# Two residual adapter layers on one core: a relay and a load of x moved, and the first weight rows landed and turned in two parts

**Profiler page.** How to read it: one execution, slowest core, us unless ns; L and a number is a source line. 1 busy time by engine, 2 the same in 40 slices (tenths; PEclk the granted TensorE clock), 3 DMA queues, 4 the chain that set the end, 5 groups by cost and what they waited for, 6 DMA issues and landing times.

```text
span 375.2 us, 5077 instructions
## 1 busy us (share of the span) xinstructions
PE 363.2 (97%) x1587; PEld 295.2 (79%) x1588; DVE 264.1 (70%) x324; ACT 169.3 (45%) x196; POOL 304.6 (81%) x136
## 2 busy tenths in 40 slices
PE   8699998799999999999999999999999999999996
PEld 4388886688888888888888888888888888888885
DVE  2587927879595977959596795959679595968911
ACT  3256325454453635445454634545454444545420
POOL 1189966699979988898879888899888898798880
PEclk9989999999999999999999999999999999999999
DMA  7999999999999999999999999999999999991111
GB/s 223 316 312 311 286 345 291 345 299 359 372 271 266 296 334 316 249 246 333 321 265 272 255 371 287 269 245 313 326 279 262 259 296 244 199 179 56 56 56 56
DMA packets 92034, 99.77 MB, mean 266 GB/s; under 512 B 4980, under 2 KB 85876, under 8 KB 92020
## 3 DMA queue, kind: packets, MB, share of 16 engines
q1 hardware_dynamic: 47650, 51.91, 51.2%
q10 hardware_dynamic: 44370, 47.72, 47.6%
HBM read 82.84 MB, written 8.39 MB: 243 GB/s over the span
## 4 chain that ended last, share of the span: by engine, by line
PE 86%; DMA 6%; POOL 2%; DVE 2%; issue 1%; ACT 1%; ACTq 1%; SPq 0%; POOLq 0%
PE acc L453 86%; DMA raw<-weights 3%; DMA blocks<-kept 3%; POOL w_lo L430 2%; DVE turned L242 1%; ACTq L153 1%; ACT w_hi L337 1%; DVE kept L279 0%; DMA held<-ids 0%; DVE turned L249 0%; DVE w_lo L256 0%; SPq L115 0%; ACT w_hi L341 0%; DVE a_lo L273 0%; SPq L128 0%
## 5 line engine op out<-in xcount | busy, mean ns | idle before, releaser
L430 POOL TENSOR_TENSOR w_lo<-turned,w_hi 128x1024 fp32r<-128x1024 f32 x126 | 300.8, 2410 | 43.0 <-ACT w_hi L337 43.0
L337 ACT CAST w_hi<-turned 128x1024 fp32r<-128x1024 f32 x126 | 132.9, 1055 | 166.6 <-PE acc L453 101.3
L453 PE MATMUL acc<-w_hi,a_hi 128*128 128x512 f32 x512 | 200.2, 391 | 7.2 <-POOL w_lo L430 3.7
L453 PE MATMUL acc<-w_lo,a_hi 128*128 128x512 f32 x512 | 199.8, 390 | 0.0
L453 PE MATMUL acc<-w_hi,a_lo 128*128 128x512 f32 x512 | 199.7, 390 | 0.0
L242 DVE STREAM_TRANSPOSE turned<-raw 128x1024 f32<-128x1024 f32 x126 | 149.2, 1213 | 1.6 <-POOL w_lo L430 1.0
L453 PEld LDWEIGHTS acc<-w_hi,a_hi 128*128 128x128 f32 x512 | 96.5, 188 | 28.6 <-POOL w_lo L430 4.5
L453 PEld LDWEIGHTS acc<-w_hi,a_lo 128*128 128x128 f32 x512 | 96.5, 189 | 20.1
L453 PEld LDWEIGHTS acc<-w_lo,a_hi 128*128 128x128 f32 x512 | 96.6, 189 | 19.9
L279 DVE TENSOR_TENSOR kept<-acc,kept 128x512 f32<-128x512 f32 x64 | 41.3, 686 | 88.4 <-PE acc L453 88.4
L266 DVE STREAM_TRANSPOSE a_turned<-blocks 128x512 f32<-128x512 f32 x60 | 41.6, 693 | 5.5 <-DMA blocks<-kept 5.5
(11 more groups left out here) (10 smaller groups left out, 3.1 us busy)
## 6 DMA issues: line engine op xcount, KB each, us to landing
raw<-weights ACTq DMA_DIRECT2D x64, 512.0 KB, 11.2
raw<-weights SPq DMA_DIRECT2D x64, 512.0 KB, 10.9
out<-kept SPq DMA_DIRECT2D x15, 512.0 KB, 7.0
kept<-x ACTq DMA_DIRECT2D x5, 1024.0 KB, 13.4
blocks<-kept SPq DMA_DIRECT2D x64, 64.0 KB, 6.3
blocks<-kept ACTq DMA_DIRECT2D x64, 64.0 KB, 9.8
blocks<-x ACTq DMA_DIRECT2D x14, 256.0 KB, 10.9
blocks<-x SPq DMA_DIRECT2D x14, 256.0 KB, 12.0
```

What stands on the lines that cost most here:

```text
L337: nc.scalar.copy(w_hi[:, u % RING, :, :], turned[:, u % RING, :, :]).then_inc(w_hi_ready, 1)
L430: nc.gpsimd.tensor_tensor(w_lo[:, slot, :, :], turned[:, slot, :, :], w_hi[:, slot, :, :].bitcast(F32), ALU.subtract).then_inc(w_lo_ready, 1)
L453: done = pe.matmul(acc[h][i][:, :], rows, weights[:, u % RING, t, :], start=tile == 0 and rows is hi and weights is w_hi, stop=tile == TIL ...
```

**Starting point.**

| | before |
|---|---|
| median of 3 runs | 376.46 us |
| the runs | 374.81 to 390.49 us |
| profiled execution: time, span | 376.87 us, 375.2 us |
| TensorE busy | 363.2 us (97%) |
| GpSimd busy | 304.6 us (81%) |
| VectorE busy | 264.1 us (70%) |
| ScalarE busy | 169.3 us (45%) |
| DMA | 99.77 MB, mean 266 GB/s |

**Reference program.**

```python
def reference(x, itok_B_1_14, itok_B_3_7, L0_cond_weight, L1_cond_weight):
    # x (8, 256, 1024); L0 weights (16, 1024, 1024); L1 weights (8, 1024, 1024); ids (8,)
    x = x + einsum('bij,bkj->bik', x, L0_cond_weight[itok_B_1_14])
    x = x + einsum('bsi,boi->bso', x, L1_cond_weight[itok_B_3_7])
    return x
```

**Patch.**

- The first 512 weight rows of stage 0 are loaded as two parts of 256 rows, with a semaphore for each, and VectorE, ScalarE and GpSimd turn, round and take remainders of the first two units part by part. TensorE waits for both parts of a unit.
- The second warm-up has 30 matmuls instead of 22.
- ScalarE's queue issues its share of the second relay of batch 0 ahead of stage 2's second half of weights, at unit 0 of stage 1 instead of unit 1; its loads for stage 3's first half and of x's blocks for batch 2 come a unit later. SyncE's loads of stage 2's first half no longer wait in between for stage 1's.
- `kept` of batch 2 (1 MB of x) is loaded at the end of stage 1, behind the second relay of batch 1, instead of before stage 1.

```diff
--- before.py
+++ after.py
@@ -13,7 +13,7 @@
 BANK = 512
 RING = 4
 LEAD = 3
-WARM_UP = (14, 22)
+WARM_UP = (14, 30)
 FIRST = 2
 ROWS_AT = 4
 
@@ -33,6 +33,8 @@
     ROWS = S // P
     TILES = D // P
     HALVES = D // BANK
+    ROW_BLOCKS = BANK // BLOCK // 2
+    PARTS = (slice(0, BANK // 2), slice(BANK // 2, BANK))
     PAIRS = TILES // 2
     UNITS = HALVES * PAIRS
     WIDE = D // QUADRANTS
@@ -85,6 +87,7 @@
         first_turned = sem("first_turned")
         first_hi_ready = sem("first_hi_ready")
         first_lo_ready = [sem(f"first_lo_ready{t}") for t in range(2)]
+        first_raw_landed = [sem(f"first_raw_landed{part}") for part in range(2)]
         raw_landed = [[sem(f"raw_landed{s}{h}") for h in range(HALVES)] for s in range(2)]
         first_x_landed = [sem(f"first_x_landed{i}") for i in range(ROWS)]
         first_x_spread = sem("first_x_spread")
@@ -108,7 +111,8 @@
 
         def raw_loads(stage, h):
 
-            return stage // 2 + 1
+
+            return stage // 2 + (0 if stage % 2 == 0 and h == 0 else 1)
 
         def adapter_of(queue, stage):
             layer, b = layer_of(stage), batch_of(stage)
@@ -130,6 +134,13 @@
                     weights[adapter, BANK * h:BANK * (h + 1), columns(q)]
                     .rearrange("(b k) j -> k b j", k=BLOCK),
                 ).then_inc(raw_landed[stage % 2][h], 16)
+
+        def load_first_rows(queue, quadrants, adapter, part):
+
+            for q in quadrants:
+                queue.dma_start(raw[0][0][BLOCK * q:BLOCK * (q + 1), ROW_BLOCKS * part:ROW_BLOCKS * (part + 1), :],
+                                weights0[adapter, PARTS[part], columns(q)]
+                                .rearrange("(b k) j -> k b j", k=BLOCK)).then_inc(first_raw_landed[part], 16)
 
         def load_x_blocks(queue, quadrants, b, landed):
             for q in quadrants:
@@ -171,15 +182,16 @@
             load_first_x(sp, 0)
             sp.wait_ge(ids_landed[0], 16)
             adapter = adapter_of(sp, 0)
-            load_half(sp, EVEN, 0, adapter, 0)
+            for part in range(2):
+                load_first_rows(sp, EVEN, adapter, part)
             sp.wait_ge(first_x_landed[0], 16)
             load_half(sp, EVEN[:1], 0, adapter, 1)
             sp.wait_ge(a_hi_ready, PAIRS)
             load_half(sp, EVEN[1:], 0, adapter, 1)
-            sp.wait_ge(raw_landed[0][0], LOADED)
+            sp.wait_ge(first_raw_landed[1], LOADED)
             load_x_blocks(sp, EVEN, 1, x_blocks_landed[1])
             adapter = adapter_of(sp, 1)
-            sp.wait_ge(first_hi_ready, 2)
+            sp.wait_ge(first_hi_ready, 2 * FIRST + 2)
             load_half(sp, EVEN[:1], 1, adapter, 0)
             sp.wait_ge(raw_landed[0][1], LOADED)
             load_half(sp, EVEN[1:], 1, adapter, 0)
@@ -192,15 +204,12 @@
             sp.wait_ge(ids_landed[1], 16)
             adapter = adapter_of(sp, 2)
             relay(sp, EVEN, 0, 0)
-            sp.wait_ge(first_turned, 2 * FIRST)
+            sp.wait_ge(first_turned, 4 * FIRST)
             sp.wait_ge(w_turned, PAIRS - FIRST)
-            load_half(sp, EVEN[:1], 2, adapter, 0)
-            sp.wait_ge(raw_landed[1][1], LOADED)
-            load_half(sp, EVEN[1:], 2, adapter, 0)
+            load_half(sp, EVEN, 2, adapter, 0)
             relay(sp, EVEN, 0, 1)
             sp.wait_ge(w_turned, UNITS - FIRST)
             load_half(sp, EVEN, 2, adapter, 1)
-            load_x_kept(sp, 2)
             for stage in range(1, STAGES):
                 after = stage + 2
                 layer, b = layer_of(stage), batch_of(stage)
@@ -220,6 +229,8 @@
 
                             sp.wait_ge(rows_turned, PAIRS * (stage_of(1, b) - 2))
                         relay(sp, EVEN, b, h)
+                        if stage == 1 and h == 1:
+                            load_x_kept(sp, 2)
                     elif stage < LAST or h == 0:
                         store(b, h)
             for i in range(ROWS):
@@ -238,22 +249,23 @@
                     dve.wait_ge(w_lo_ready, UNITS * stage + u - RING - FIRST + 1)
                 elif UNITS * stage + u >= RING:
                     for t in range(2):
-                        dve.wait_ge(first_lo_ready[t], u - RING + 1)
+                        dve.wait_ge(first_lo_ready[t], FIRST + u - RING + 1)
                 nc.vector.transpose(
                     turned[:, u % RING, :, :].rearrange("p t (b k) -> p t b k", k=BLOCK),
                     raw[stage % 2][h][:, :, 2 * BLOCK * pair:2 * BLOCK * (pair + 1)]
                     .rearrange("p b (t r) -> p t b r", t=2),
                 ).then_inc(w_turned, 1)
 
-            def turn_first(u, t):
+            def turn_first(u, t, part):
                 nc.vector.transpose(
-                    turned[:, u, t, :].rearrange("p (b k) -> p b k", k=BLOCK),
-                    raw[0][0][:, :, BLOCK * (2 * u + t):BLOCK * (2 * u + t + 1)],
+                    turned[:, u, t, PARTS[part]].rearrange("p (b k) -> p b k", k=BLOCK),
+                    raw[0][0][:, ROW_BLOCKS * part:ROW_BLOCKS * (part + 1), BLOCK * (2 * u + t):BLOCK * (2 * u + t + 1)],
                 ).then_inc(first_turned, 1)
 
-            def first_remainder(u):
-                dve.wait_ge(first_hi_ready, 2 * u + 1)
-                nc.vector.tensor_tensor(w_lo[:, u, 0, :], turned[:, u, 0, :], w_hi[:, u, 0, :].bitcast(F32),
+            def first_remainder(u, part):
+                dve.wait_ge(first_hi_ready, 2 * (FIRST * part + u) + 1)
+                nc.vector.tensor_tensor(w_lo[:, u, 0, PARTS[part]], turned[:, u, 0, PARTS[part]],
+                                        w_hi[:, u, 0, PARTS[part]].bitcast(F32),
                                         ALU.subtract).then_inc(first_lo_ready[0], 1)
 
             def spread_first_x(i):
@@ -298,13 +310,12 @@
                 spread_first_x(i)
             for g in range(PAIRS):
                 row_remainders(0, g)
-            dve.wait_ge(raw_landed[0][0], LOADED)
-            for t in range(2):
-                turn_first(0, t)
-            first_remainder(0)
-            for t in range(2):
-                turn_first(1, t)
-            first_remainder(1)
+            for part in range(2):
+                dve.wait_ge(first_raw_landed[part], LOADED)
+                for u in range(FIRST):
+                    for t in range(2):
+                        turn_first(u, t, part)
+                    first_remainder(u, part)
             turn_weights(0, 2)
             for stage in range(STAGES):
                 for u in range(UNITS):
@@ -336,9 +347,9 @@
                 act.wait_ge(w_turned, UNITS * stage + u - FIRST + 1)
                 nc.scalar.copy(w_hi[:, u % RING, :, :], turned[:, u % RING, :, :]).then_inc(w_hi_ready, 1)
 
-            def round_first(u, t):
-                act.wait_ge(first_turned, 2 * u + t + 1)
-                nc.scalar.copy(w_hi[:, u, t, :], turned[:, u, t, :]).then_inc(first_hi_ready, 1)
+            def round_first(u, t, part):
+                act.wait_ge(first_turned, 2 * (FIRST * part + u) + t + 1)
+                nc.scalar.copy(w_hi[:, u, t, PARTS[part]], turned[:, u, t, PARTS[part]]).then_inc(first_hi_ready, 1)
 
             def round_rows(stage, g):
                 act.wait_ge(rows_turned, PAIRS * stage + g + 1)
@@ -350,7 +361,8 @@
             nc.scalar.copy(primer[:, 1:2], primer[:, 0:1])
             act.wait_ge(ids_landed[0], 16)
             adapter = adapter_of(act, 0)
-            load_half(act, ODD, 0, adapter, 0)
+            for part in range(2):
+                load_first_rows(act, ODD, adapter, part)
             for q in ODD:
                 for g in (0, 1) if q == ODD[0] else (2, 3):
                     round_rows(0, g)
@@ -360,7 +372,10 @@
             adapter = adapter_of(act, 1)
             for u in range(FIRST):
                 for t in range(2):
-                    round_first(u, t)
+                    round_first(u, t, 0)
+            for u in range(FIRST):
+                for t in range(2):
+                    round_first(u, t, 1)
                 load_half(act, (ODD[u],), 1, adapter, 0)
             round_weights(0, 2)
             for stage in range(STAGES):
@@ -383,15 +398,20 @@
 
                             act.wait_ge(w_turned, PAIRS - FIRST)
                         load_half(act, (ODD[u - PAIRS],), 2, adapter, 0)
-                    if stage == 0 and u == UNITS - 1:
+                    if stage == 1 and u == 0:
+                        relay(act, ODD, 0, 1)
 
                         act.wait_ge(w_turned, UNITS - FIRST)
                         load_half(act, ODD[:1], 2, adapter, 1)
-                    if stage == 1 and u == 0:
+                    if stage == 1 and u == 1:
                         load_half(act, ODD[1:], 2, adapter, 1)
-                    if stage == 1 and u == 1:
-                        relay(act, ODD, 0, 1)
-                    if 0 < stage < STAGES - 2 and u % PAIRS in (1, 2):
+                        adapter = adapter_of(act, after)
```

(20 more changed lines are left out.)

**Estimate beforehand.** TensorE was taken to bound the kernel, busy for 363.2 of 375.2 us. About 2 us at the start plus 3.7 at the border gave 5.7 off 376.5, so 370.8 us, range 368.5 to 374.5.

**Effect.** New time over old: 0.9858, so faster.

| | before | changed |
|---|---|---|
| first job: median (range) | 376.46 us (374.58 to 390.49) | 371.35 us (370.78 to 377.12) |
| first job: ratio, 95% interval | | 0.9858 (0.9812 to 0.9903) |
| second job: median (range) | 377.60 us (374.94 to 380.39) | 371.69 us (370.88 to 372.64) |
| second job: ratio, 95% interval | | 0.9845 (0.9786 to 0.9904) |

The change saves 1.4 to 1.6%, 5 to 6 us.

What follows compares the result with a forecast made beforehand.

Steps and rivals of the forecast that it cites:

- The border's size: Border of stages 1 and 2: TensorE loses 3.7 us to late remainders, nearly all of which should come back.
- The border's cause: Border of stages 1 and 2: relay out some 4 us earlier, 1 MB of x gone, block loads behind a rounding.
- The start's first term: Start of stage 0: half-size steps after the second 256 rows land let TensorE begin about 1.0 us earlier, near 16.6.
- The clock's term: First matmuls of stage 0: filling the gap with warm-ups regains 1.4 us, less some 0.5 us for GpSimd's first remainder.
- Adding the two gains: Whole kernel: about 2 us at the start and 3.7 us at the border add to 5.7 us.
- The rest: Remaining 13 stages: untouched, since the last landing of each still has slack there.
- the forecast's way to a slower kernel: First weights or stage 0's second half land 3 us late, blocked issue costs 3.7 again: about 379; slower 0.04.

**Why the time was forecast nearly right and its cause only in part.**

The forecast was 370.8 us within 368.5 to 374.5, and 371.35 was measured. The main cause of the gain is that 1 MB of x (the `kept` rows of batch 2) no longer travels on SyncE's queue during stage 1. With that load alone put back into the changed kernel it took 379.16 us, more than the 376 to 378 of the kernel before; with ScalarE's old order alone put back it took 372.34. (These two were timed in a later job, on another chip, than the 371.69 of the changed kernel; by ratio to the kernel before the three stand at 1.0061, 0.9884 and 0.9845.)

- **The border's size: right.** The forecast took the whole wait of TensorE at the border of stages 1 and 2, 3.7 us, as the gain. The wait fell from 3.66 to 0.69 us, and with only the border's part of the change the last 1320 products began 3.69 us earlier (68.67, before 72.36); that kernel took 373.04 us against 377.60 before.
- **The border's cause: wrong in its weights.** The forecast gave three reasons without a share for each: the second relay (the copies of layer 1's sum to where layer 2 reads it) issued some 4 us earlier with 1 MB of weights fewer ahead of it, x's blocks issued behind a rounding, and 1 MB of x out of the stretch. Two of the three are ScalarE's order. The step that missed is to read VectorE's wait of 5.46 us for the relay and ScalarE's issue of 6.67 us as causes in themselves. With ScalarE's old order and without the megabyte, VectorE still waited 5.00 us and TensorE lost only 1.30. With the new order and the megabyte, VectorE had the relay at 51.49 without a wait, and TensorE still lost 4.32 us in one wait: the same late queue held ScalarE in the issue of x's blocks for 5.83 us and in the next relay from 63.35, ahead of stage 2's roundings.
- **What each is worth.** With the megabyte gone the new order brings 0.65 us by the medians (372.34 to 371.69) or 1.5 by the ratios, with intervals that overlap; with it present the new order was, if anything, slower (379.16, against 377.14 for the start's part alone). In ScalarE's old order, taking the megabyte out, along with SyncE's dropped wait, was worth 4.8 us by the medians (377.14 and 372.34, from different jobs) or 3.9 by the ratios (0.9988 and 0.9884). What the dropped wait alone is worth was not tried; until the 4 KB pieces start at 54 us the two kernels moved nearly the same amount (3.44 and 3.46 MB from 44 us on).
- **How the megabyte acts.** Between 56 and 64 us the two queues moved 753 and 754 packets before, but SyncE's, with its 4 KB pieces, held the engines for 69.9% of the time and ScalarE's for 37.4%; ScalarE's queue moved 0.74 MB, and 1.40 once the load was gone. The total also fell, to 283 GB/s from 349. ScalarE issues transfers and rounds in one order, so a queue that drains late stops its roundings (with the megabyte put back, the issue from 63.35 took 4.87 us and the next rounding began at 68.32), then GpSimd's remainders, then TensorE. The Trainium skill, DMA: Bandwidth & Descriptors, section Queues, rings and completion order, states that each DMA engine goes round the queues that have work packet by packet. The equal counts with unequal time agree with that.
- **The start's first term: right in kind, slightly too large.** Half-size steps were to let TensorE begin 1.0 us earlier. It began at 16.84 instead of 17.60, 0.76 earlier, and the gap ahead of it was still 1.38 us, where under 1 was forecast.
- **The clock's term: its size came out, its cause only half.** The forecast took 1.4 us for seven matmuls at half clock as a fixed cost of a gap of 3.55 us, to be got back by filling the gap, less 0.5: 0.9 us. In the profiles the products of stage 0 took 23.65 us before (17.60 to 41.25) and 22.63 in the changed kernel (16.84 to 39.47), 1.02 less. But the full clock alone does not bring that, and such a gap does not always bring the low clock. With the old start and only the border changed, TensorE stood idle for 3.39 us and was granted the full clock all the same, and stage 0's products took 23.35 us (17.55 to 40.90), only 0.30 less than before: most of what the clock won was lost in a wait of 1.03 us for GpSimd at 24.26. The Trainium skill, TensorE: Matmul & The Clock Gate, section Part 1: The HAM clock gate, says that the number of slow matmuls at the start of a kernel changes from run to run of one kernel. Seven slow matmuls in one trace and none in the other after nearly the same gap are in line with it, though these are two kernels. Whether the eight extra warm-ups pay was not settled: with 22 of them the kernel took 372.27 us, with 30 it took 371.69, and their ranges overlap (the mean clock was 0.995 in two of four executions with 22, and 1.000 in all four with 30).
- **What made the clock pay.** Landing and turning the first rows in two parts did more than shorten the first steps. The first full remainder was also through earlier, so that the wait at the third unit was 0.26 us where the full-clock kernel without the two parts had 1.03. Stage 0 ended 1.78 us earlier in all, near the 2 us of the forecast. The forecast had allowed 0.5 us for that remainder; the clock won back without the two parts would have paid 1.03 there.
- **Adding the two gains: near enough in the traces.** The last 1320 products began 1.06 us earlier with the start's part alone, 3.69 with the border's alone and 5.04 with both. The start alone ended stage 0 2.16 us earlier, but the border's wait grew from 3.66 to 4.69 us and took half of that back, since the relay's landing (58.36, before 58.88) hardly depends on when TensorE begins; that kernel took 377.14 us, ratio 0.9988 (0.9921 to 1.0056). Once the border was freed, the start gave 1.35 us (373.04 to 371.69), less than the 2 of the forecast.
- **The rest: right.** From the third unit of stage 2, the 1320 remaining products took 299.51 us both before and after. Of the forecast's way to a slower kernel, the first half did not come about: the smaller first loads did not delay the weights (VectorE's first turn of the last part was at 15.35, the first turn before at 15.37). The second half, a blocked issue ahead of stage 2's roundings, is what the changed kernel's execution of 377.12 us shows (issue at 62.60, TensorE's wait 3.43 us), and what the megabyte put back brings in earnest.

**What to carry to other kernels.**

Before counting what a reordered queue will win, look at who shares the DMA engines: compare the packets and the engine share of each queue in the window where the wait ends. Here a load with 4 KB packets that nobody needed yet cut the other queue to half (0.74 MB instead of 1.40 in 8 us), and as ScalarE issues on that queue and also computes, its arithmetic stopped too. A long wait or a long issue is not a cause by itself: ask whether the bound engine waits at its end. Gains ahead of a point whose time is set by transfers can be lost there in part until that point is freed (here 1.03 of 2.16 us), so test the parts alone and together.

**What was not expected of the hardware.**

- While 4 KB packets were in flight beside 1 KB ones, the whole core moved 283 GB/s (1507 packets in 8 us, 2.26 MB) against 349 GB/s (2852 packets, 2.79 MB) without them, at about the same busy share of the DMA engines (70 + 37% and 56 + 54%). No run here shows why.
- A gap of 3.39 us on TensorE was followed by a granted clock of 1.00, one of 3.55 us by half clock for seven matmuls. Waits of 4.3 us (the megabyte put back) and 3.43 us (the changed kernel's execution of 377.12 us) in the middle of the work were followed by a low clock, 0.50 over 71 to 75 us and 0.57 over the same stretch; the products behind took 301.96 and 301.13 us instead of 299.51, so the low clock cost 2.45 and 1.62 us on top of the waits.
